# Sorting tokens for eight experts in two groups, with units of 128 rows

## The diff under test

The tokens are sorted as two groups, the first six chunks and the last two, each with regions of its own, a table of its own and units of 128 rows: 55 and 23. The units are written out without loops on every engine, and the projection of a unit comes two units after its first layer. A sorted row is now 528 bytes, the 16-bit halves and four floats: the token's number, its first expert, its share and the difference to the other share; so both scatters of a chunk send the same rows, and the share is applied when a unit's result leaves PSUM. The first group's results are loaded, added and put through the norm's statistics among the units of the second group. The shares come from a tanh on ScalarE for each chunk, and the second norm uses VectorE's steps for the root.

```diff
-UT = 256
+UT = 128
+GROUPS = ((0, 6), (6, 8))
-ROW = 2 * C + 2
+ROW = C + 4
+GU = [(TOP_K * (b - a) * CH + E * (UT - 1)) // UT for a, b in GROUPS]
+XR = 8
+YR = 8
+HR = 4
+BATCH = 4
@@ SyncE
+            end_pads(0)
+            group_sorted(0)
+            for n in range(XR):
+                load_unit(n)
+            end_pads(1)
+            for n in range(XR, GU[0]):
+                load_unit(n)
+            group_sorted(1)
+            for n in range(GU[0], GU[0] + XR + 1):
+                load_unit(n)
+            results_out(GU[0])
+            for k in range(*GROUPS[0]):
+                load_results(k)
+                load_unit(GU[0] + XR + 1 + k)
...
+            results_out(UNITS)
+            for k in range(*GROUPS[1]):
+                load_results(k)
@@ TensorE
-            with pe.Fori(1, PASSES) as g:
-                e = experts_of(g * BODY - 3)
-                for j in range(BODY):
-                    u = Unit(g, j)
-                    unit_turn(u)
-                    unit_fc(u.back(1), e[j + 1])
-                    unit_proj(u.back(2), e[j])
+            for n in range(UNITS + 3):
...
+                if n < UNITS:
+                    unit_turn(n)
+                if 1 <= n <= UNITS:
+                    unit_fc(n - 1, e[n - 1])
+                if n >= 3:
+                    unit_proj(n - 3, e[n - 3])
@@ ScalarE
+            def weigh(c):
+
+                act.wait_ge(gap_done, c.n + 1)
+                nc.scalar.activation(tanh[:, :], gap[:, :], ACT.Tanh, scale=0.5).then_inc(tanh_done, 1)
...
+            for n in range(UNITS + 3):
+                if n < UNITS:
+                    unit_xt(n)
+                if 1 <= n <= UNITS:
+                    unit_gelu(n - 1)
+                if n >= 3:
+                    unit_y(n - 3)
@@ VectorE
+            first = GU[0] + 7
+            for n in range(1, UNITS + 1):
+                unit_split(n - 1)
+                if (n - 1) % BATCH == 0:
+                    unit_meta((n - 1) // BATCH)
+                k = n - first
+                if k - 1 in range(*GROUPS[0]):
+                    second_results(k - 1)
+                if k - 2 in range(*GROUPS[0]):
+                    chunk_stats(0, k - 2)
+                if k - 2 == GROUPS[0][1]:
+                    norm_group(0)
+            for k in range(*GROUPS[0]):
+                finish(0, k)
+            for k in range(*GROUPS[1]):
+                second_results(k)
+                chunk_stats(1, k)
+            norm_group(1)
+            for k in range(*GROUPS[1]):
+                finish(1, k)
@@ GpSimd
+            def scatter(c):
+
+                pool.wait_ge(ids_done, c.n * 2 + 2)
+                pool.wait_ge(mixrow_done, c.n * 2 + 2)
+                pool.wait_ge(slot_done, c.n + 1)
+                hold_wait()
+                for k in range(TOP_K):
+                    for t in range(TILES):
+                        g_.indirect_dma_start(sorted_x, bass.IndirectOffsetOnAxis(ap=slot[c.par][:, k, t:t + 1].bitcast(U32), axis=0),
+                                              rows[c.par][:, t, :], None).then_inc(scattered[c.par], 16)
...
+            for n in range(UNITS):
+                put_results(n)
+                if n + 3 - GU[0] - 7 in range(*GROUPS[0]):
+                    first_results(n + 3 - GU[0] - 7)
+            for k in range(*GROUPS[1]):
+                first_results(k)
```

More of the change, by code:

```diff
@@ L28 @@
 SF = NS * FC
-UT = 256
-UH = UT // P
-CAP = TOKENS + UT
-ROW = 2 * C + 2
[L33 to L37, removed]
+UT = 128
+GROUPS = ((0, 6), (6, 8))
+CAP = max(b - a for a, b in GROUPS) * CH + UT
+BASES = [0, E * CAP + UT]
+DUMPS = [BASES[g] + E * CAP for g in range(2)]
+SORTED = DUMPS[1] + UT
+ROW = C + 4
+GU = [(TOP_K * (b - a) * CH + E * (UT - 1)) // UT for a, b in GROUPS]
+OFF = [0, GU[0]]
+UNITS = sum(GU)
+AHEAD = 10
+XR = 8
+YR = 8
+HR = 4
+BATCH = 4
+MR = 16
 EXPERT_BITS = E.bit_length() - 1
@@ L54, in __init__ @@
         self.half, self.par, self.n = half, par, half * 2 + par
[L57 to L73, removed]
 LAST0, LAST1 = (Chunk(CHUNKS // 2 - 1, i) for i in range(2))
+LN = (GROUPS[0][1] - GROUPS[0][0]) * TILES
 def build(nc, xT, w_att, vecs, w_sh, w_rt, cent, bias, kf, kh, kid, out):
@@ L169, in build @@
         slot = [sb(f"slot{i}", [P, TOP_K, TILES], I32) for i in range(2)]
-        cnt_f = sb("cnt_f", [P, E])
-        cnt_i = sb("cnt_i", [P, E], I32)
+        end_row = [sb(f"end_row{g}", [P, E], I32) for g in range(2)]
+        counts = [sb(f"counts{g}", [P, E]) for g in range(2)]
         tile_i = sb("tile_i", [P, E], I32)
+        tile_n = sb("tile_n", [P, E], I32)
         tile_f = sb("tile_f", [P, E])
@@ L190, in build @@
[L190 to L199, removed]
@@ L202, in build @@
[L202 to L208, removed]
@@ L209, in build @@
-        fin = [sh_raw[:, i // 2, i % 2 * CH:(i % 2 + 1) * CH].rearrange("p (t d) -> p t d", d=C) for i in range(4)]
+        pad = sb("pad", [P, ROW])
+        xs = sb("xs", [P, XR, ROW])
+        xs_h = xs.rearrange("p t c -> p (t c)").bitcast(F16).rearrange("p (t c) -> p t c", c=2 * ROW)
+        second = sb("second", [P, MR])
+        unit_id = sb("unit_id", [P, MR], I32)
+        unit_z = sb("unit_z", [P, MR])
+        weight = sb("weight", [P, MR])
+        ys = [sb(f"ys{i}", [P, C]) for i in range(YR)]
@@ new lines, in build @@
+        waiter = sb("waiter", [P, 2], I32)
+        zeros = sb("zeros", [P, 2], I32)
+        hid = sb("hid", [P, 4, CH])
+        ux = [sb(f"ux{i}", [P, 2, UT], F16) for i in range(2)]
+        uhid = [sb(f"uhid{i}", [P, FC * UT]) for i in range(2)]
+        hid_h = [sb(f"hid_h{i}", [P, FC * UT], F16) for i in range(HR)]
+        hid_l = [sb(f"hid_l{i}", [P, FC * UT], F16) for i in range(HR)]
+        late = rt_w.rearrange("p e s n -> p (e s n)").bitcast(F32).rearrange("p (k t d) -> p k t d", t=TILES, d=TOP_K * C)
@@ L295, in build @@
         table_ready = sem("table_ready")
-        xs_in = [sem(f"xs_in{i}") for i in range(RING)]
+        xs_in = [sem(f"xs_in{i}") for i in range(XR)]
+        u_meta = sem("u_meta")
+        u_step = sem("u_step")
         u_ids = sem("u_ids")
@@ L355, in _ @@
             sp.wait_ge(pad_made, 2)
-            sp.dma_start(sorted_x[DUMP:DUMP + UT, :].rearrange("(j p) w -> p j w", p=P), pad[:, :, :]).then_inc(pads_out, 16)
+            for g in range(2):
+                sp.dma_start(sorted_x[DUMPS[g]:DUMPS[g] + UT, :], pad[:, :]).then_inc(pads_out, 16)
             with sp.Fori(1, CHUNKS // 2) as h:
@@ L392, in _, with end_pads @@
[L392 to L402, removed]
+            def end_pads(g):
+                sp.wait_ge(ends_ready, g + 1)
+                ends = nc.values_load_multi_w_load_instructions(end_row[g][0:1, 0:E], engines=[mybir.EngineType.SP],
+                                                                min_val=0, max_val=DUMPS[g])[1]
+                for r in ends:
+                    sp.dma_start(sorted_x[bass.ds(r, UT), :], pad[:, :]).then_inc(pads_out, 16)
@@ new lines, in group_sorted, with load_unit @@
+            def group_sorted(g):
+                sp.wait_ge(pads_out, 16 * (2 + E * (g + 1)))
+                for i in range(2):
+                    sp.wait_ge(scattered[i], GROUPS[g][1] // 2 * TILES * TOP_K * 16)
+                sp.wait_ge(table_ready, g + 1)
+            def load_unit(n):
+                r = sp.value_load(unit_row[0:1, n:n + 1], min_val=0, max_val=DUMPS[1])
+                if n >= XR:
+                    sp.wait_ge(u_turned, n - XR + 1)
+                    sp.wait_ge(u_meta, (n - XR) // BATCH + 1)
+                    sp.wait_ge(u_ids, (n - XR) // BATCH + 1)
+                sp.dma_start(xs[:, n % XR, :], sorted_x[bass.ds(r, UT), :]).then_inc(xs_in[n % XR], 16)
@@ new lines, in results_out, with load_results @@
+            def results_out(units):
+                for i in range(YR):
+                    sp.wait_ge(y_out[i], len(range(i, units, YR)) * 16)
+            def load_results(k):
+                sp.dma_start(yl[k], yl_v[k]).then_inc(yl_in[k], 16)
+            end_pads(0)
[8 more added lines that the diff above has]
+                load_unit(n)
@@ new lines, in _ @@
+            results_out(GU[0])
+            for k in range(*GROUPS[0]):
+                load_results(k)
+                load_unit(GU[0] + XR + 1 + k)
+            for n in range(GU[0] + XR + 1 + GROUPS[0][1], UNITS):
+                load_unit(n)
+            results_out(UNITS)
+            for k in range(*GROUPS[1]):
+                load_results(k)
+            for k in range(CHUNKS):
+                sp.wait_ge(fin_act[k], FIN_ACT)
+                sp.wait_ge(fin_dve[k], TILES - FIN_ACT)
+                sp.dma_start(out_v[k], base[:, k * TILES:(k + 1) * TILES, :]).then_inc(stored, 16)
@@ L519, in _, with unit_turn @@
             step(None, LAST1, None, None)
[L522 to L525 removed]
+            def unit_turn(n):
+                pe.wait_ge(xs_in[n % XR], (n // XR + 1) * 16)
+                if n >= 2:
```

(165 more changed lines are left out.)

464 lines of the change are left out of this document (137 added, 327 removed).

## What the kernel has to compute

```python
x = L0_attn_x                                             # (4, 1024, 128)
x = _layernorm(x + _L0_attn_ref(x, ...), axis=-1)
raw = jnp.einsum('bsd,ed->bse', x, centroids)             # 8 experts
routing_scores = jax.nn.sigmoid(raw)
balanced = jax.nn.sigmoid(raw + routing_bias)
_, top_idx = jax.lax.top_k(balanced, 2)
gathered = jnp.take_along_axis(routing_scores, top_idx, axis=-1)
top_w = jax.nn.softmax(gathered, axis=-1)
combine = jnp.sum(jax.nn.one_hot(top_idx, E) * top_w[..., None], axis=-2)
h_sh = jax.nn.gelu(jnp.einsum('bsd,nfd->bsnf', x, Wfc_sh), approximate=False)   # 2 shared, 512 wide
shared_out = jnp.einsum('bsnf,ndf->bsd', h_sh, Wproj_sh)
h_r = jax.nn.gelu(jnp.einsum('bsd,efd->bsef', x, Wfc_r), approximate=False)     # 8 routed, 512 wide
expert_out = jnp.einsum('bsef,edf->bsed', h_r, Wproj_r)
routed_out = jnp.einsum('bsed,bse->bsd', expert_out, combine)
x = _layernorm(x + shared_out + routed_out, axis=-1)
```

## Where the time went without the edit

| what | value |
|---|---|
| median of 3 runs | 433.3 us (431.84 to 434.63) |
| the profiled execution | 435.73 us, span 433.8 us |
| TensorE busy | 314.5 us (72%) |
| VectorE busy | 307.5 us (71%) |
| ScalarE busy | 212.6 us (49%) |
| GpSimd busy | 207.0 us (48%) |
| 20 to 160 us: TensorE, VectorE busy | 121.28, 130.21 of 140 us |
| 215 to 240 us: TensorE busy, granted clock | 15.71 of 25 us, 0.80 |
| 265 to 290 us: TensorE, VectorE, ScalarE, GpSimd busy | 21.49, 15.05, 12.40, 16.56 of 25 us |
| 390 to 412 us: TensorE, VectorE busy | 0.00, 15.38 of 22 us |

### Its profile

The page is one execution under the profiler, slowest core; times in us unless marked ns, Lnnn a source line. Parts: engine busy times, 40 slices in busy tenths (PEclk is TensorE's granted clock), DMA queues, the critical chain, the costliest instruction groups (busy, mean ns, idle before and its releaser), DMA issues.

```text
span 433.8 us, 9442 instructions
## 1 busy us (share of the span) xinstructions
PE 314.5 (72%) x2760; PEld 233.1 (54%) x2761; DVE 307.5 (71%) x868; ACT 212.6 (49%) x370; POOL 207.0 (48%) x250
## 2 busy tenths in 40 slices
PE   3639898998989889677647978988878979840000
PEld 1234756666574747457435866866757767730000
DVE  2999998988989898877531655655555745724996
ACT  1517385756657483933314644535454554530064
POOL 0200255463726264664650365675656655763830
PEclk9967999999999999998977999999999999995555
DMA  8111030302112120000182022221222222207424
GB/s 251 52 25 48 10 88 27 99 24 62 62 30 85 30 85 14 24 26 20 44 134 59 29 74 74 62 73 54 69 64 61 65 54 64 61 11 231 156 74 121
DMA packets 29530, 29.27 MB, mean 67 GB/s; under 512 B 4396, under 2 KB 25133, under 8 KB 29376
## 3 DMA queue, kind: packets, MB, share of 16 engines
q1 hardware_dynamic: 24960, 20.51, 17.4%
q0 software_dynamic: 4544, 8.44, 6.3%
HBM read 17.22 MB, written 12.62 MB: 69 GB/s over the span
## 4 chain that ended last, share of the span: by engine, by line
PE 28%; DVE 27%; POOL 14%; issue 13%; DMA 6%; another core or an unknown queue 6%; ACT 4%; POOLq 0%; SPq 0%; DVEq 0%; ACTq 0%
PE ps L566 11%; PE ps L550 10%; POOL sorted_x L1269 9%; DVE inverse L826 4%; DMA sorted_x<-rows,slot 3%; DVE relu L1163 3%; PE ps L454 2%; PE ps L528 2%; POOL num L1249 2%; DVE bst L1170 2%; POOL ap_ L1244 2%; DVE gated L832 1%; PE ps L445 1%; DVE bst L882 1%
## 5 line engine op out<-in xcount | busy, mean ns | idle before, releaser
L1306 POOL DMA_INDIRECT routed_y<-ys,unit_id x78 | 83.2, 1066 | 25.8 <-issue 24.2
L454 PEld LDWEIGHTS ps<-sh_raw,hid 128*128 128x128 f32 x512 | 68.5, 200 | 24.0 <-issue 10.6
L454 PE MATMUL ps<-sh_raw,hid 128*128 128x128 f32 x512 | 71.2, 287 | 10.8 <-ACT hid L649 6.0
L1269 POOL DMA_INDIRECT sorted_x<-rows,slot x64 | 70.0, 1093 | 18.9 <-issue 18.7
L1143 DVE TENSOR_SCALAR hid_h<-hid 128x512 f16<-128x512 f32 x78 | 34.2, 439 | 61.2 <-ACT hid L712 53.2
L649 ACT ACTIVATE hid<-ps 128x512 f32<-128x512 f32 x64 | 37.3, 597 | 73.8 <-PE ps L445 62.8
L550 PE MATMUL ps<-x1t,rt_w 128*128 128x256 f16 x468 | 60.9, 276 | 8.3 <-issue 6.7
L566 PE MATMUL ps<-rt_w,hid_h 128*128 x624 | 61.4, 221 | 4.9 <-issue 3.1
L712 ACT ACTIVATE hid<-ps 128x512 f32<-128x512 f32 x78 | 44.4, 609 | 27.0 <-remote 18.0
L566 PE MATMUL ps<-rt_w,hid_l 128*128 x312 | 55.8, 220 | 0.9 <-issue 0.9
L566 PEld LDWEIGHTS ps<-rt_w,hid_h 128*128 128x128 f16 x624 | 49.8, 98 | 11.6 <-issue 9.2
(11 more groups left out here) (154 smaller groups left out, 506.0 us busy)
## 6 DMA issues: line engine op xcount, KB each, us to landing
xs<-sorted_x SPq DMA_DIRECT2D x39, 129.0 KB
stage<-in_w_rt SPq DMA_DIRECT2D x8, 512.0 KB
rt_w<-routed_y SPq DMA_DIRECT2D x8, 512.0 KB, 7.6
xt<-in_xT SPq DMA_DIRECT2D x8, 256.5 KB, 3.1
out<-sh_raw SPq DMA_DIRECT2D x8, 256.0 KB, 2.3
routed_y<-ys,unit_id POOLq DMA_INDIRECT x78
sorted_x<-pad SPq DMA_DIRECT2D x9, 129.0 KB
sh_raw<-in_w_sh SPq DMA_DIRECT2D x1, 1024.0 KB, 6.2
```

The lines of the kernel that those rows point to most:

```text
L454: mm = nc.tensor.matmul(Y[:, t * C:(t + 1) * C], HID[f % 4][:, t * P:(t + 1) * P], sh_raw[:, 1, f * P:(f + 1) * P], start=(f == 0 and t == ...
L1269: g_.indirect_dma_start(sorted_x, bass.IndirectOffsetOnAxis(ap=slot[c.par][:, k, t:t + 1].bitcast(U32), axis=0), rows[src][:, t, :], None) ...
L1306: g_.indirect_dma_start(routed_y, bass.IndirectOffsetOnAxis(ap=unit_id[u.buf][:, k:k + 1].bitcast(U32), axis=0), ys[u.buf][:, k, :], None, ...
```

## On the chip

Change in run time: +9.8%.

The kernel after takes 476.81 us (median of 10 runs, 473.22 to 479.42) against 434.05 us before (431.84 to 437.96): a ratio of 1.0983, 95% interval 1.0941 to 1.1025. It is about 43 us slower. Medians count every run, while a ratio and its interval count only the runs in the faster of the two states that executions fall into. The profiled execution has a span of 471.0 us, 37.2 us above that of before.

The account below looks back on a forecast made before the run. Attention was taken as bounded by VectorE, GpSimd close behind, the units by TensorE, with TensorE idle in the tail, the largest term. Terms: 433 - 26 - 20 + 8 - 4 = 391 us, range 374 to 412 us.

Parts of the forecast that it names:

- the units' work: Expert units on TensorE: 78 of 128 rows have the same products, so its work hardly changes, 117 us of the 151.
- The step of before: Expert units on TensorE: about 3.0 us per 256 rows with the turns.
- The loops: Unit stage: TensorE's idle time put down to issue should partly go with the loops, 20 us off.
- The tail: After the last unit: two chunks instead of eight left to combine, 21 us instead of 47, so 26 us go.
- Its price: Unit stage: first six chunks summed on VectorE and GpSimd while about eight units run, 8 us added.
- The attention stage: Before the units: one scatter no longer waits for the one before; less table and weights cost, 4 us off.
- The case against: Written-out units: instruction loading or register work holds each at 2.7 us, about 460 us; slower by over 1% had chance 0.04.

## Looking back

### Why the prediction was wrong

**The main cause.** The kernel got slower, 434.05 to 476.81 us, because the instructions that set the weight addresses by the unit's expert have doubled for the same rows, 16 to 32 for 256 rows, and can no longer be hidden under TensorE's products. With constant experts, which takes all of them away and leaves the products as they are, the kernel after takes 422.56 us; with constant experts in the projection alone, which takes half of them, 429.93 us. Twelve products of 128 columns with eight address instructions among them take 1.13 us, twelve without 0.67 us: 58 ns for each. The median step from unit to unit bears that out: it fell from 2.62 to 2.16 us when eight went. Sixteen make 0.93 us of the 1.17 us between the median step and the shortest step without them (1.45 us); the rest lies mostly ahead of the first layer, where the expert's number is decoded. The stage of the units grew from 149.6 to 222.7 us, and that is more than the whole loss.

The granted clock, 0.92 over the stage and 0.99 before, explains little of it. Without the steps that read the experts' table, 13 steps of the kernel after that lay mostly at the 1.2 GHz level have a median of 2.80 us and 49 steps at the 2.4 GHz level one of 2.60 us, so the lower level cost about 3 us.

**The step that failed** is the one on the units' work: twelve 256-column products or twenty-four 128-column ones take 1.3 us each, "so TensorE's work hardly changes". For the products that is true; 24 narrow ones do take 1.34 us where nothing stands between them. Left out was what stands between them. The forecast counted the products' rows and columns and not the instructions that each unit needs whatever its size. A unit of half the rows has the same 16 address instructions. What hides them is time left over on the queue. In the kernel after, the address instructions follow each other 124 ns apart, so a quarter of a layer, two of them and three products, takes 248 ns to issue. Three 128-column products need only 168 ns (56 ns each), so the queue never gets ahead: an address instruction runs 0.1 us before its product throughout. In the kernel before, a quarter holds three products of 109 ns (327 ns) or six of 56 ns (336 ns), and there the address instructions run up to 0.96 us ahead. Even when all eight of a projection were crowded among its first twelve products, the time hardly moved (438.64 against 437.52 us), although fewer projections then ran without gaps.

**The step of before was read from a clean unit.** The forecast took about 3.0 us as the step of 256 rows, from a unit whose two layers took 1.31 and 1.34 us. That was one of the best units: the best step is 2.87 us, the median of all is 3.41 us. Little of that difference is address instructions; at the full clock, gaps of under 0.2 us between products, theirs included, cost the projections about 2 us in all. In 10 of the 39 projections the second half waits for VectorE's split, and its first product starts 0.14 us after the split has ended, as in these lines (start us, us):

```profile
281.80 0.69 DVE L1145 SCALAR_TENSOR_TENSOR hid_l<-hid,hid_h 128x512 f16<-128x512 f32 x1
282.63 0.41 PE L566 MATMUL ps<-rt_w,hid_h 128*128 x2 [0.15 <-issue]
```

The one projection on the chain of waits that took 1.84 us in one piece, from 272.32 us, began while the granted clock was 0.50 (269.9 to 273.2 us). The other gaps were not taken apart.

**The loops** were put at 20 us. Written out on all five engines, the kernel before takes 432.15 us against 437.52 us; on TensorE alone, 437.08 against 437.2 us. So this term was about 5 us. The idle time that the forecast named for it, 6.7 and 3.1 us, came to 9.8 us from the start, of which a part was to go; 20 us were not in those rows. The rest of what was put down to the loops' gaps was in part the slower ordinary steps.

**The tail** was right: 26 us forecast, 27.4 us measured (47.8 to 20.4 us from the last product to the end). The combining of the first six chunks does lie under the units now. Its price was put at 8 us; between 412 and 434 us VectorE is busy for 21.31 of 22 us and TensorE for 18.55, so a price is likely, but no run measured it alone.

**The attention stage** was forecast to give 4 us; the units start 8.5 us earlier, and VectorE's wait for GpSimd's numerator between 60 and 200 us fell from 7.0 to 4.1 us. The rest of the 8.5 us was not taken apart. GpSimd was also not the engine close behind VectorE by its busy time: between 20 and 160 us it was busy for 57.97 of 140 us, TensorE for 121.28.

**The case against**, the way to be slower that the forecast held to be the strongest, named "instruction loading or register work per product" and 2.7 us a unit, and gave about 460 us; with the forecast's other terms it is 433 + 60 - 26 + 8 - 4 = 471 us. The register work is what happened, with a median of 2.62 us and a mean of 2.86 us a unit (222.7 / 78). Instruction loading is not: with 40 of the 78 units in a loop on TensorE, the kernel after takes 483.39 us and the step stays at 2.67 us. The mechanism was named and priced, and should have had far more than a chance of 0.04, since the count of these instructions can be read from the code.

**Had the address instructions cost nothing**, 391 us would still have been missed: with constant experts 422.56 us are left. There the median step is 1.94 us though products alone allow 1.45 us, and TensorE waits 15.5 us for ScalarE's copy of the turned rows and 12.7 us for VectorE's split; with the address instructions in place these waits were 0.4 and 0.9 us. The forecast left 139 us for the stage (151 - 20 + 8), which had room for only part of that.
